# GpSimd's index sum is awaited by a semaphore, not by a drain, ahead of five gathers

### What does this kernel compute?

```python
f = jnp.fft.rfft(xh, axis=-1)
corr = jnp.fft.irfft(f * jnp.conj(f), n=L, axis=-1)
weights, delay = jax.lax.top_k(corr, 6)          # log(1024); one of them is lag 0
tmp_corr = jax.nn.softmax(weights, axis=-1)
idx = (init_index[None, None, None, None, :] + delay[..., None]) % L
pattern = jnp.take_along_axis(xh[:, :, :, None, :], idx, axis=-1)
delays_agg = jnp.sum(pattern * tmp_corr[..., None], axis=-2)
...
h = h + attn(layernorm(h))
h = h + ffn(layernorm(h))
```

### What does the change do?

The index sum now increments a semaphore of its own, `idx_ready`; GpSimd waits for that count where it drained before. Then it increments one more semaphore, `may_gather`, for which nobody waits, and issues the five gathers as before. Nothing else differs.

```diff
-        names = ("stats1 rstd1 norm1 xn_ready ...
+        names = ("idx_ready stats1 rstd1 norm1 xn_ready ...
...
         gathered = [sem(f"gathered{s}") for s in range(GATHERS)]
+        may_gather = sem("may_gather")
...
                     upto(pool, "vals_ready", r, u, 1)
-                    G.tensor_tensor(idx[:, :], lag[:, :], rowbase[:, :].broadcast_to([P, GATHERS]), ALU.add)
-                    pool.drain()
+                    G.tensor_tensor(idx[:, :], lag[:, :], rowbase[:, :].broadcast_to([P, GATHERS]), ALU.add)\
+                        .then_inc(S["idx_ready"], 1)
+                    upto(pool, "idx_ready", r, u, 1)
+                    pool.sem_inc(may_gather, 1)
                     for s in range(GATHERS):
                         G.indirect_dma_start(gb[:, s], None, twice[(u + 1) % 2],
                                              bass.IndirectOffsetOnAxis(ap=idx[:, s:s + 1], axis=0)).then_inc(gathered[s], 16)
```

More of the change, by code:

```diff
@@ L672, in tower @@
         base_ready = sem("base_ready")
-        names = ("stats1 rstd1 norm1 xn_ready fold_even even_folded fold_odd1 fold_odd t1_done foT_hi foT_lo f_done sq_done "
+        names = ("idx_ready stats1 rstd1 norm1 xn_ready fold_even even_folded fold_odd1 fold_odd t1_done foT_hi foT_lo f_done sq_done "
                  "p_ready t2_done pT_hi pT_lo i_done o_copied corr_done vals_ready wexp_done "
```

### What does the profiler show before the change?

The page is one execution under the profiler, slowest core; times in us unless marked ns, Lnnn a source line. Parts: engine busy times, 40 slices in busy tenths (PEclk is TensorE's granted clock), DMA queues, the critical chain, the costliest instruction groups (busy, mean ns, idle before and its releaser), DMA issues.

```text
span 2167.4 us, 32865 instructions
## 1 busy us (share of the span) xinstructions
PE 1928.2 (89%) x10644; PEld 1115.5 (51%) x10644; DVE 1853.5 (86%) x3587; ACT 796.6 (37%) x1435; POOL 828.6 (38%) x913
## 2 busy tenths in 40 slices
PE   0467537999999999999999999999999999999998
PEld 0455423555555555555555555555555555555553
DVE  8999758888888888888888888888888888888874
ACT  6699832332333323333233332233323333233321
POOL 3000042444444444444444444444444444444431
PEclk9999858999999999999999999999999999999999
DMA  5277764555555545555555545555555555555542
GB/s 217 86 217 230 208 237 165 185 190 188 174 194 192 173 177 177 181 194 191 187 174 194 188 168 181 180 183 194 184 185 183 194 186 170 180 180 185 184 156 78
DMA packets 120071, 394.80 MB, mean 182 GB/s; under 512 B 12272, under 2 KB 12656, under 8 KB 119920
## 3 DMA queue, kind: packets, MB, share of 16 engines
q1 hardware_dynamic: 73968, 226.73, 29.3%
q0 software_dynamic: 46080, 167.79, 24.2%
HBM read 260.25 MB, written 134.22 MB: 182 GB/s over the span
## 4 chain that ended last, share of the span: by engine, by line
PE 31%; DVE 28%; DVEq 11%; issue 6%; POOL 5%; ACT 4%; DMA 2%; POOLq 0%; ACTq 0%
DVE x L1009 11%; PE acc L1086 11%; PE hps L1079 7%; PE acc L1094 4%; PE fe L1103 4%; PE tr L1117 3%; POOL pw L808 3%; DVEq L1011 2%; DVE st L914 2%; DVE x L938 2%; DVEq L916 2%; DMA gb<-k_twice,idx 2%; DVEq L1052 2%; DVE foT L978 2%; PE fe L1111 2%
## 5 line engine op out<-in xcount | busy, mean ns | idle before, releaser
L1086 PE MATMUL acc<-w,xT 128*128 128x512 f16 x3072 | 693.8, 379 | 0.0
L1009 DVE SCALAR_TENSOR_TENSOR x<-gb,wfac,x 128x1024 f32<-128x1024 f32 x320 | 521.3, 1629 | 27.8 <-DMA gb<-k_twice,idx 14.0
L1086 PEld LDWEIGHTS acc<-w,xT 128*128 128x128 f16 x3072 | 301.0, 99 | 320.0
L790 POOL DMA_INDIRECT gb<-k_twice,idx x320 | 307.8, 962 | 154.2 <-issue 154.2
L1094 PE MATMUL acc<-u,hT 128*128 128x512 f16 x1536 | 352.2, 379 | 1.9 <-DVE u L1022 1.0
L1079 PE MATMUL hps<-d,xT 128*128 128x512 f16 x1536 | 344.7, 381 | 9.9 <-DVE xT L1049 9.9
L1079 PEld LDWEIGHTS hps<-d,xT 128*128 128x128 f16 x1536 | 145.7, 98 | 204.0 <-DVE xT L1049 33.5
L1094 PEld LDWEIGHTS acc<-u,hT 128*128 128x128 f16 x1536 | 149.9, 98 | 156.6 <-DVE hT L926 1.4
L886 ACT ACTIVATE x2n<-x,n 128x1024 f32<-128x1024 f32 x64 | 79.4, 1240 | 382.2 <-POOL n L820 382.2
L582 PE MATMUL ps_k<-wav,wp 128*128 128x256 f32 x512 | 130.6, 419 | 77.9 <-DVE wp L566 77.9
L1103 PE MATMUL fe<-fwd,foT 128*128 128x256 f16 x1536 | 181.5, 276 | 10.4 <-DVE foT L978 9.7
(11 more groups left out here) (186 smaller groups left out, 2609.0 us busy)
## 6 DMA issues: line engine op xcount, KB each, us to landing
k_twice<-kt SPq DMA_DIRECT2D x128, 512.0 KB, 3.5
k_rows<-kst SPq DMA_DIRECT2D x64, 512.0 KB, 6.4
kt<-k_rows SPq DMA_DIRECT2D x64, 512.0 KB, 3.2
kb<-k_rows SPq DMA_DIRECT2D x64, 512.0 KB, 6.4
out<-x SPq DMA_DIRECT2D x64, 512.0 KB, 3.3
gb<-k_twice,idx POOLq DMA_INDIRECT x320, 7.2
wa<-in_w_re SPq DMA_DIRECT2D x16, 256.0 KB, 2.8
wb<-in_w_im SPq DMA_DIRECT2D x16, 256.0 KB, 3.0
```

What stands on the lines that cost most here:

```text
L790: G.indirect_dma_start(gb[:, s], None, twice[(u + 1) % 2], bass.IndirectOffsetOnAxis(ap=idx[:, s:s + 1], axis=0)).then_inc(gathered[s], 16)
L1009: last = stt(x2[:, t], gb[:, s], wf[:, t, s:s + 1], x2[:, t], ALU.mult, ALU.add)
L1086: m = mm(acc[:, o], x[:, a, c], w16[:, b, c, o * 512:(o + 1) * 512], start=c == 0 and (a, b) == (0, 0), stop=False, skip_group_check=True)
```

### How fast was the old version?

| what | value |
|---|---|
| median of three runs | 2169.3 us (2167.26 to 2173.32) |
| the profiled execution's own time | 2169.25 us |
| span of the profile | 2167.4 us |
| PE (matmul) busy | 1928.2 us, 89% |
| DVE (VectorE) busy | 1853.5 us, 86% |
| POOL (GpSimd) busy | 828.6 us, 38% |
| ACT (ScalarE) busy | 796.6 us, 37% |
| chain that ended last, by engine | PE 31%, DVE 28%, DVEq 11%, issue 6%, POOL 5%, ACT 4%, DMA 2% |
| L790, the gathers, idle of POOL before them | 154.2 us over 320 |
| L1009, VectorE's sums of the gathered rows, waiting on the gathers | 14.0 us |

### What was predicted before the run?

Steady steps were taken as bound by the matmuls and VectorE's sums of gathered rows, hardly by gathers. Filling and emptying, 3.2 us, plus steady waits, 0.6 us, gave 3.8 us off 2169.3: 2165.5 us, range 2157 to 2172 us.

### Faster or slower?

Run time went up by 0.71%.

The changed kernel took 2185.91 us (median of five runs; 2181.68 to 2186.85) against 2169.3 us, also over five runs. The ratio of the means is 1.0071, with a 95% interval of 1.0055 to 1.0087. By the medians it is slower by 16.6 us, where a gain of 3.8 us had been forecast.

The account below looks back on a forecast made before the run.

Parts of the forecast that it names:

- The bound: Steady steps, 600 to 1900 us: chain runs through matmuls and VectorE's sums; VectorE waits for gathers four times, 2.1 us.
- The size of the gap: Between index sum and first gather: mostly drain; semaphore leaves about 0.4 of 1.20 us, gathers start 0.8 us earlier.
- The step that failed: Behind the gathers: 51 us over 64 steps is nearly all moved idle time; GpSimd holds up neither ScalarE nor VectorE.
- The stated way to a slower kernel: GpSimd's folds lengthen VectorE's sums by 0.15 us in 64 steps, 10 us, about 2179 us; chance of over 0.3% slower 0.10.
- The gain that was counted: Two filling and two emptying steps give back 0.8 us each, 3.2 us; steady waits for gathers add 0.6: 3.8 us.

### Why was the prediction wrong?

**The main cause.** The change is slower because the gathers start 0.39 us earlier. In every other step, when the channel gathered is an even one, the later part of the second gather then falls on a copy of 128x2 elements on VectorE, which takes 0.38 instead of 0.16 us. The 0.22 us make VectorE's third sum of a gathered row start 12.37 instead of 12.15 us after the index sum, level with GpSimd's power sum (`pw`) at 12.41 us. The third sum now loses in 24 of 29 such steps and takes 2.39 instead of 1.28 us. These even steps last 28.63 instead of 28.04 us in the mean; the 29 of them between channels 4 and 60 make 17.0 us, which is all of the 16.6 us measured. With the copy moved ahead of the gathers, and the gathers left early, the kernel took 2173.70 us, and the kernel before with the same move 2172.70 us: the loss is gone. With nothing changed but a delay of 0.35 us behind the copy, the kernel before took 2187.39 us: the loss is there. In both cases the unchanged kernel took 2171.43 us beside them.

**Where the 17 us split.** The 0.22 us of the copy, by themselves, are 6.4 us over 29 steps. The rest, 10.6 us, is the second collision: the third sum takes 1.11 us more, the fourth 0.54 us less (1.59 instead of 2.13), since the stretched `pw` no longer holds it. The kernel after shows both cases: in 5 of its 29 even steps the third sum still won, and these took 28.22 us. Such a step:

```profile
1185.07 0.38 DVE L955 COPY nk<-n 128x2 f32<-128x2 f32 x1
...
1194.54 1.28 DVE L1012 SCALAR_TENSOR_TENSOR x<-gb,wfac,x 128x1024 f32<-128x1024 f32 x1
1194.59 2.35 POOL L811 TENSOR_TENSOR pw<-sq 128x512 f32<-128x512 f32 x1 [1.21 <-ACT sq L871]
```

**The bound.** The prediction held that in steady steps the chain runs through the matmuls and VectorE's sums, and hardly through the gathers. As to the gathers that was right: VectorE waited for a gather for 2.1 us between 600 and 1900 us before, and 0.9 us after.

**The size of the gap.** The forecast was that a semaphore leaves 0.4 of the 1.20 us between index sum and first gather, so that gathers start 0.8 us earlier. The gap stayed at 0.81 us, half the forecast gain. With semaphore and drain both it was 1.29 us. If the parts simply add, an estimate from these three gaps is 0.48 us for the drain, 0.09 for the semaphore work and 0.72 for what is neither.

**The step that failed.** The prediction held that the earlier start is idle time moved elsewhere, since behind the gathers GpSimd waits for ScalarE and VectorE "which it does not hold up". It holds VectorE up without any semaphore: the gather that now lies over the copy lengthens it by 0.22 us, and `pw` then lengthens the third sum by 1.11 us. GpSimd's 38% of busy time said nothing about this. Two signs stood in the trace of the kernel before. TensorE's transposes waited there for a `pw` stretched to 2.14 us in 23 steps between 600 and 1900 us, a wait that the prediction leaves out. `pw` made 3% of the chain there, so its collision with the third sum was already on the path, with `pw` as the loser. And in the odd steps the same copy took 0.24 us, and it ended with the gather:

```profile
1035.77 0.94 POOL L790 DMA_INDIRECT gb<-k_twice,idx  x1 [0.30 <-issue]
...
1036.46 0.24 DVE L952 COPY nk<-n 128x2 f32<-128x2 f32 x1
```

The Trainium skill, "SBUF — State Buffer", section "SBUF: two separate sides", calls the pair of ports that VectorE and GpSimd share an "exclusive lock", "not a bandwidth split". Of a VectorE instruction in a 2-port performance mode, or one with two inputs in SBUF against a GpSimd instruction that reads SBUF (as the sum and `pw` are), and GpSimd's instruction, whichever starts first holds the pair for its whole length, and the other waits. The trace agrees for the sums: where sum and `pw` met, the sum's 1.28 us became 2.39 with `pw` at its 1.26, or `pw`'s 1.26 became 2.14 with the sum at its 1.28. In either order the loser ended 1.1 us after the winner. It agrees in part for the gather: a copy that started 0.16 us into one was not held, copies that started 0.55 to 0.70 us into one were held to its end. That a gather could hold these ports fits what the Trainium skill says under "DMA: Bandwidth & Descriptors", section "SWDGE vs HWDGE vs iDMA": GpSimd writes such a DMA's descriptors to rings in SBUF. The ports themselves were not measured here; that a gather in its later part holds up the copy was. GpSimd's recorded spans are rough, so where in a gather the hold begins is known only by these recorded starts.

**The stated way to a slower kernel.** It named VectorE's sums being lengthened by the folds that follow the gathers, for 10 us. The sums were lengthened, by 15.5 us net over the 320. But not because GpSimd's work moved onto them: `pw` waits for ScalarE and starts 12.41 us after the index sum in both kernels, and it was the sum that moved. GpSimd's fold `odd` does start 0.1 us earlier, but the kernel with the moved copy has it earlier still, without the loss. That this way to a slower kernel came near in size (10 us) was luck: it put 0.15 us on each of 64 steps, where the even steps lost 0.59 us and the odd ones nothing. A slower kernel had been given a chance of 0.10. The loss is a step and no even slope: put into the even steps of the kernel before, a delay of 0.12 us cost 2.7 us in all, one of 0.35 us cost 16.0 us.

**The gain that was counted.** The 3.8 us were to come from waits for gathers, mostly while the pipeline fills and empties. VectorE's waits for gathers did fall, from 14.0 to 10.1 us, but the span outside the 57 steps from channel 4 to 60, where the pipeline fills and empties, grew by 0.4 us. The wait is no measure of the earlier start either: it was 9.8 us in the kernel with semaphore and drain both, whose gathers start 0.10 us later than before. What sets these few waits was not looked into.

### What carries over to other kernels?

Before moving work on GpSimd, even from one idle gap to another, lay its instructions beside VectorE's in the timeline and look for instructions on either engine that are longer than their usual length. Look at which instruction of the other engine ends with such a one or just before its end: that pair may exclude each other. Where two such instructions start close together, the kernel can stand on an edge. Here the third sum led `pw` by 0.26 us: a delay of 0.12 us cost just itself, and one of 0.22 us brought the two within 0.05 us and cost 0.67 us in the steps where the order turned. Test it with a small delay ahead of the pair in two sizes.

### What did the runs show of the hardware?

- An indirect gather held up a VectorE copy of 128x2 elements only in its later part: started 0.16 us into a gather of 0.94 us the copy took 0.16 us; started 0.55 us in, 0.38 us; started 0.70 us in, 0.24 us; in the last two cases it ended with the gather.
- Who wins between the third sum and `pw` is decided sharply: over the even steps of all seven kernels traced, wherever the two started within 0.3 us of each other, the sum won whenever its recorded start lay 0.049 us or more ahead of `pw`'s, and lost with 0.047 us or less.
- The gap between the index sum and the first gather was 1.20 us with a drain, 0.81 us with a semaphore wait and an increment, 1.29 us with the drain and both semaphore instructions, and between two gathers 0.30 us.
